# The masks of the first two ranks in a convolutional expert mixture: VectorE's comparison replaced by products on GpSimd

### What is the reference?

```python
E, K = (4, 2)
B, C, H, W = (16, 256, 64, 64)
...
x_s, x_d = (x[:, :Cs], x[:, Cs:])
h = silu(dwconv3(x_s, sw_dw) * sbn1_s + sbn1_b)
out_s = silu(conv1x1(h, sw_pw) * sbn2_s + sbn2_b)
g = jnp.mean(x_d, axis=(2, 3))
g = silu(g @ rw1.T + rb1)
logits = g @ rw2.T + rb2
probs = softmax(logits, axis=-1)
topw, topi = top_k(probs, K)
gate = sum(one_hot(topi, E) * topw[..., None], axis=1)

def expert(we, s1, b1, wd, s2, b2, wp, s3, b3):
    h = silu(conv1x1(x_d, we) * s1 + b1)
    h = silu(dwconv3(h, wd) * s2 + b2)
    return conv1x1(h, wp) * s3 + b3 + x_d
...
out_d = einsum('ebchw,be->bchw', eouts, gate)
out = conv1x1(concatenate([out_s, out_d], axis=1), pw) * bn_s + bn_b
return out + x
```

### What was edited?

GpSimd makes the two masks itself. From the rank r it takes 1-r, 2-r and 3-r in one subtraction, multiplies the last two, multiplies that with 1-r for the first mask and with r for the second, and multiplies both by constants (1/6 and 1/2), so that each is 1 at its rank and 0 at the other three. These are five more small operations on GpSimd per image, each waiting for the one before it; VectorE's comparison, and the two hand-overs between the engines around it, are gone. The numbers of the later route parts shift by five, their places in GpSimd's list are kept but for a few, and the packed constants grow by 12 columns.

```diff
-S_PLACE = S_IOTA + K * E
-S_CONV = S_PLACE + K * E
+S_RANKS = S_IOTA + K * E
+S_UNIT = S_RANKS + 3 * E
+S_CONV = S_UNIT + K * E
...
-N_DVE, N_POOL = 8, 27
-POOL_RANK, POOL_IDX, POOL_DEN, POOL_NORM, POOL_GATE_SUM = 4, 8, 9, 12, 19
+N_DVE, N_POOL = 7, 32
+POOL_IDX, POOL_DEN, POOL_NORM, POOL_GATE_SUM = 13, 14, 17, 24
...
-             ("proj", 0, 0), ("tap", 0, 3, 1), ("place", 8), ("tap", 1, 8, 1), ("tap", 0, 4, 1))
-POOL_ORDER = (("route", 8, 7), ("add", 4, 1), ("route", 13, 6), ("add", 5, 1), ("route", 0, 8), ("route", 21, 5),
-              ("route", 14, 6), ("add", 6, 1), ("route", 22, 5), ("route", 15, 6), ("route", 1, 8),
-              ("route", 2, 8), ("route", 23, 5), ("route", 3, 8), ("route", 16, 6), ("add", 7, 1), ("route", 9, 7),
-              ("add", 8, 1), ("route", 24, 5), ("route", 10, 7), ("route", 4, 8), ("route", 11, 7),
-              ("route", 5, 8), ("route", 6, 8), ("route", 25, 5), ("route", 17, 6), ("route", 12, 7),
-              ("route", 18, 6), ("route", 19, 6), ("route", 7, 8), ("add", 1, 2), ("add", 2, 2), ("route", 26, 5),
-              ("route", 20, 6), ("add", 3, 2))
+             ("proj", 0, 0), ("tap", 0, 3, 1), ("tap", 1, 8, 1), ("tap", 0, 4, 1))
+POOL_ORDER = (("route", 13, 7), ("add", 4, 1), ("route", 18, 6), ("add", 5, 1), ("route", 0, 8), ("route", 26, 5),
+              ("route", 19, 6), ("add", 6, 1), ("route", 27, 5), ("route", 20, 6), ("route", 1, 8),
+              ("route", 2, 8), ("route", 28, 5), ("route", 3, 8), ("route", 21, 6), ("add", 7, 1),
+              ("route", 14, 7), ("add", 8, 1), ("route", 29, 5), ("route", 15, 7), ("route", 4, 8),
+              ("route", 5, 8), ("route", 6, 8), ("route", 7, 8), ("route", 8, 8), ("route", 9, 8),
+              ("route", 16, 7), ("route", 10, 8), ("route", 11, 8), ("route", 30, 5), ("route", 22, 6),
+              ("route", 17, 7), ("route", 23, 6), ("route", 24, 6), ("route", 12, 8), ("add", 1, 2), ("add", 2, 2),
+              ("route", 31, 5), ("route", 25, 6), ("add", 3, 2))
 SP_ORDER = (("unshuffle_conv", 1), ("unshuffle_sconv", 1), ("load_res", 1), ("store", 0, 0), ("load_slots", 3),
             ("fetch", 8), ("load_sum", 11), ("store", 1, -2), ("fill_slots", 3), ("load_xd", 6))
...
+        rank_left = sb("rank_left", [3, E])
+        rank_rest = sb("rank_rest", [E])
...
                 elif part == 4:
-                    pool.wait_ge(dve_route, N_DVE * i_static + 6)
+                    tt(rank_left[:], stat[:, S_RANKS:S_RANKS + 3 * E].rearrange("p (s e) -> p s e", s=3),
+                       rank[:].unsqueeze(1).broadcast_to([P, 3, E]), ALU.subtract)
+                elif part == 5:
+                    tt(rank_rest[:], rank_left[:, 1, :], rank_left[:, 2, :], ALU.mult)
+                elif part in (6, 7):
+                    tt(hit[:, part - 6, :], rank_rest[:], rank_left[:, 0, :] if part == 6 else rank[:], ALU.mult)
+                elif part == 8:
+                    tt(hit[:], hit[:], stat[:, S_UNIT:S_UNIT + K * E].rearrange("p (s e) -> p s e", s=K), ALU.mult)
+                elif part == 9:
                     tt(idx_terms[:], hit[:], stat[:, S_IOTA:S_IOTA + K * E].rearrange("p (s e) -> p s e", s=K), ALU.mult)
-                elif part == 5:
+                elif part == 10:
                     halves(idx_terms2[:], idx_terms[:])
...
+                elif part == 13:
                     pool.wait_ge(act_zsilu, i_static + 1)
                     tt(den[:], zed[:], zsilu[:], ALU.subtract)
-                elif part == 9:
+                elif part == 14:
+                    pool.wait_ge(dve_route, N_DVE * i_static + 6)
+                    tt(prob[:], zsilu[:], rden[:], ALU.mult)
+                elif part == 15:
...
-            def place(k):
-                i_static = k // CHUNKS
-                dve.wait_ge(pool_route, N_POOL * i_static + POOL_RANK)
-                nc.vector.tensor_tensor(hit[:], rank[:].unsqueeze(1).broadcast_to([P, K, E]),
-                                        stat[:, S_PLACE:S_PLACE + K * E].rearrange("p (s e) -> p s e", s=K),
-                                        ALU.is_equal).then_inc(dve_route, 1)
...
-    packed[:, S_PLACE:S_PLACE + K * E] = np.repeat(np.arange(K, dtype=np.float32), E)[None, :]
+    packed[:, S_RANKS:S_RANKS + 3 * E] = np.repeat(np.arange(1, 4, dtype=np.float32), E)[None, :]
+    packed[:, S_UNIT:S_UNIT + K * E] = np.repeat(np.array([1 / 6, 1 / 2], np.float32), E)[None, :]
```

More of the change, by code:

```diff
@@ L458, in halves @@
                     tt(dst, src[..., 0:n], src[..., n:2 * n], ALU.add)
-                if part not in (0, 4, 8, 9, 12, 16):
+                if part not in (0, 13, 14, 17, 21):
                     pool.wait_ge(pool_route, done + part)
@@ L473, in route @@
                 elif part == 4:
-                    pool.wait_ge(dve_route, N_DVE * i_static + 6)
+                    tt(rank_left[:], stat[:, S_RANKS:S_RANKS + 3 * E].rearrange("p (s e) -> p s e", s=3),
[7 more added lines that the diff above has]
+                elif part == 9:
                     tt(idx_terms[:], hit[:], stat[:, S_IOTA:S_IOTA + K * E].rearrange("p (s e) -> p s e", s=K), ALU.mult)
-                elif part == 5:
+                elif part == 10:
                     halves(idx_terms2[:], idx_terms[:])
-                elif part == 6:
+                elif part == 11:
                     halves(idx_f[:].unsqueeze(2), idx_terms2[:])
-                elif part == 7:
+                elif part == 12:
                     if i_static >= 1:
@@ L485, in route @@
                     nc.gpsimd.tensor_copy(idx[:], idx_f[:]).then_inc(pool_route, 1)
-                elif part == 8:
+                elif part == 13:
                     pool.wait_ge(act_zsilu, i_static + 1)
                     tt(den[:], zed[:], zsilu[:], ALU.subtract)
-                elif part == 9:
-                    pool.wait_ge(dve_route, N_DVE * i_static + 7)
[L491 to L507, removed]
@@ new lines, in route @@
+                elif part == 14:
+                    pool.wait_ge(dve_route, N_DVE * i_static + 6)
+                    tt(prob[:], zsilu[:], rden[:], ALU.mult)
+                elif part == 15:
+                    halves(prob2[:], prob[:])
+                elif part == 16:
+                    halves(norm[:], prob2[:])
+                elif part == 17:
+                    pool.wait_ge(pool_route, done + 15)
+                    tt(gate_terms[:], hit[:], both(prob[:]), ALU.mult)
+                elif part == 18:
+                    halves(gate_terms2[:], gate_terms[:])
+                elif part == 19:
+                    halves(gate_raw[:].unsqueeze(2), gate_terms2[:])
+                elif part == 20:
+                    tt(gate_all[:], gate_terms[:, 0, :], gate_terms[:, 1, :], ALU.add)
+                elif part == 21:
+                    pool.wait_ge(pool_route, done + 20)
+                    pool.wait_ge(dve_route, N_DVE * i_static + 7)
@@ L508, in route @@
                     tt(gate[:, par, :], gate_raw[:], rnorm[:].broadcast_to([P, K]), ALU.mult)
-                elif part == 17:
+                elif part == 22:
                     tt(gate_all[:], gate_all[:], rnorm[:].broadcast_to([P, E]), ALU.mult)
-                elif part == 18:
+                elif part == 23:
                     if i_static >= 2:
@@ L514, in route @@
                     halves(gate_sum[:, par, :], gate[:, par, :])
-                elif part == 19:
+                elif part == 24:
                     tt(fb_terms[:], b3_out[:], gate_all[:].unsqueeze(1).broadcast_to([P, 2, E]), ALU.mult)
-                elif part == 20:
+                elif part == 25:
                     halves(fb_terms2[:], fb_terms[:])
-                elif part == 21:
+                elif part == 26:
                     halves(fb_sum[:].unsqueeze(2), fb_terms2[:])
-                elif part == 22:
+                elif part == 27:
                     if i_static >= 2:
@@ L525, in route @@
                     tt(fbias[:, par, :], fb_sum[:], stat[:, S_BNB:S_BNB + 2], ALU.add)
-                elif part in (23, 24):
-                    s = part - 23
+                elif part in (28, 29):
+                    s = part - 28
                     pool.wait_ge(sel_in[par], 16 * K * (i_static // 2 + 1))
@@ L531, in route @@
                 else:
-                    s = part - 25
+                    s = part - 30
                     if i_static >= 2:
@@ L799, in step @@
                         compare(k + lag)
-                    elif name == "place" and last_chunk(k + lag):
-                        place(k + lag)
                     elif name == "invert" and last_chunk(k + lag):
```

### What did one profiled run look like?

The page is one execution under the profiler, slowest core; times in us unless marked ns, Lnnn a source line. Parts: engine busy times, 40 slices in busy tenths (PEclk is TensorE's granted clock), DMA queues, the critical chain, the costliest instruction groups (busy, mean ns, idle before and its releaser), DMA issues.

```text
span 1781.8 us, 33418 instructions
## 1 busy us (share of the span) xinstructions
PE 1720.2 (97%) x11684; PEld 783.1 (44%) x11684; DVE 1596.3 (90%) x1476; ACT 1571.9 (88%) x1890; POOL 1292.4 (73%) x948
## 2 busy tenths in 40 slices
PE   4799999999999999999999999999999999999997
PEld 1344444444444444444444444444444444444443
DVE  1899989999999999999999999999989999899995
ACT  4999999999999999989989999998998999888972
POOL 1877777777767777777777777777777777777772
PEclk9999999999999999999999999999999999999999
DMA  6756767767776776767667676776767668666552
GB/s 219 235 198 208 250 219 232 226 220 231 226 237 211 239 231 208 247 220 233 219 217 242 220 235 219 236 223 218 240 218 238 221 206 251 200 215 206 185 182 107
DMA packets 207671, 391.45 MB, mean 220 GB/s; under 512 B 23056, under 2 KB 154128, under 8 KB 199312
## 3 DMA queue, kind: packets, MB, share of 16 engines
q1 hardware_dynamic: 207504, 389.31, 68.6%
HBM read 185.80 MB, written 67.11 MB: 142 GB/s over the span
## 4 chain that ended last, share of the span: by engine, by line
PE 79%; DVE 12%; issue 5%; ACT 2%; DMA 1%; SPq 0%; POOL 0%; DVEq 0%; ACTq 0%; POOLq 0%
PE mm L911 22%; PE mm L833 20%; PE mm L899 19%; PE mm L847 13%; DVE acc L759 7%; PE mm L871 5%; DVE hit L725 2%; DVE out_d L772 1%; DVE x_res L785 1%; DMA x_sum<-x 1%; ACT prod L616 1%; ACT h L589 0%; PE mm L929 0%; DMA sel<-experts 0%; ACT h L639 0%
## 5 line engine op out<-in xcount | busy, mean ns | idle before, releaser
L442 POOL TENSOR_TENSOR part_sum<-part_sum,prod 128x1008 f32<-128x1008 f32 (+3 forms) x512 | 1189.7, 2324 | 418.4 <-ACT prod L616 393.1
L759 DVE SCALAR_TENSOR_TENSOR acc<-h,sel,acc 128x1008 f32<-128x1008 f32 (+3 forms) x1024 | 1249.7, 1259 | 16.2 <-ACT h L589 7.0
L616 ACT ACTIVATE prod<-h,sel 128x1008 f32<-128x1008 f32 (+3 forms) x512 | 569.4, 1126 | 0.0
L833 PE MATMUL mm<-x_d,sel 128*128 128x512 f32 x1024 | 486.6, 599 | 19.6 <-DMA sel<-experts 10.5
L899 PE MATMUL mm<-h,proj_w 128*128 128x512 f32 x1024 | 458.2, 601 | 4.1 <-ACT h L639 3.0
L833 PEld LDWEIGHTS mm<-x_d,sel 128*128 128x128 f32 x1024 | 194.6, 192 | 270.3 <-issue 206.7
L589 ACT ACTIVATE h<-mm,sel 128x1024 f32<-128x1024 f32 x192 | 230.7, 1202 | 81.8 <-PE mm L833 81.7
L899 PEld LDWEIGHTS mm<-h,proj_w 128*128 128x128 f32 x1024 | 190.0, 190 | 235.3 <-issue 232.6
L911 PE MATMUL mm<-out_s,pw_s 128*128 128x512 f32 x512 | 247.8, 606 | 6.6 <-ACT out_s L665 4.2
L911 PE MATMUL mm<-out_d,pw_s 128*128 128x512 f32 x512 | 241.9, 595 | 0.0
L639 ACT ACTIVATE h<-acc,sel 128x1024 f32<-128x1024 f32 x128 | 154.0, 1203 | 28.5 <-DVE acc L759 28.5
(11 more groups left out here) (61 smaller groups left out, 869.1 us busy)
## 6 DMA issues: line engine op xcount, KB each, us to landing
x_slot<-xs SPq DMA_DIRECT2D x64, 1056.0 KB, 5.6
h_slot<-h_rows SPq DMA_DIRECT2D x512, 132.0 KB, 2.7
x_sum<-x SPq DMA_DIRECT2D x64, 512.0 KB, 6.7
x_d<-x SPq DMA_DIRECT2D x64, 512.0 KB, 4.3
h<-conv_out SPq DMA_DIRECT2D x256, 128.0 KB, 2.5
h2s<-sconv_out SPq DMA_DIRECT2D x256, 128.0 KB, 2.0
x_res<-x SPq DMA_DIRECT2D x64, 512.0 KB, 3.9
out<-x_res SPq DMA_DIRECT2D x64, 512.0 KB, 2.9
```

Source lines behind the costliest of these rows:

```text
L442: nc.gpsimd.tensor_tensor(total, total, prod[:, (n - 1) % PRODS, rows, x0:x1], ALU.add).then_inc(pool_add, 1)
L616: nc.scalar.activation(dst[:, r0 - ROWS * c:r1 - ROWS * c, x0:x1], h[:, POOL_BLOCK, r0 + dy:r1 + dy, x0 + dx:x1 + dx], ACT.Copy, scale=wei ...
L759: nc.vector.scalar_tensor_tensor(dst, src, w, dst, ALU.mult, ALU.add).then_inc(dve_tap[b], 1)
L833: mmul = nc.tensor.matmul(ps[:, HALF * n:HALF * (n + 1)], weights(par, b // 2, X_EXP + P * (b % 2), P), x_d[:, par, ROWS * c + ROWS // 2 * ...
```

### How long did it take before?

| What | Before |
|---|---|
| Median of three executions | 1784.42 us |
| Profiled execution: its own time, its span | 1783.66 us, 1781.8 us |
| TensorE matmuls (PE) busy | 1720.2 us, 97% |
| VectorE (DVE) busy | 1596.3 us, 90% |
| ScalarE (ACT) busy | 1571.9 us, 88% |
| GpSimd (POOL) busy | 1292.4 us, 73% |
| The masks on VectorE, 128x8, 16 times | 30.0 us, 1878 ns in the mean |
| TensorE granted clock, mean | 0.995 |

### Faster or slower?

Run time went down by 0.67%.

The kernel after takes 1772.05 us (median of 6 executions, 1771.42 to 1772.54) against 1784.22 us before (6 executions, 1783.16 to 1785.23). The ratio is 0.9933, with a 95% interval of 0.9923 to 0.9943: 12.2 us faster, by the interval 10.2 to 13.7 us. The profiled executions' spans differ by 1781.8 - 1770.4 = 11.4 us.

What follows compares the result with a forecast made beforehand. The prediction took TensorE to bound the kernel: 1784.4 us, less 9.3 for its stalls, plus 1.2 lost at the start, gave 1776.3 us, with a range of 1774.5 to 1779.5.

Steps and rivals of the forecast that it cites:

- the price of the stops: TensorE's 14 waits for VectorE's x_res, once per image, at most 0.7 us each, were put at 9.3 us in all.
- The stall should vanish whole: Taking the 2.03 us comparison off VectorE, three times the 0.7 us stall, should remove TensorE's wait for x_res completely.
- At most 9.3 us are to be had: Gain limited to TensorE's 14 listed waits between 100 and 1700 us; 1.3 us of each comparison only becomes VectorE idle time.
- it waits for only one thing: Between 100 and 1700 us TensorE was said to wait only for VectorE's x_res, 14 times, 9.3 us in all.
- About 1.2 us are lost once at the start: Five added operations lengthen GpSimd's rank to idx_terms chain from 0.48 to about 1.6 us, delaying the first weights.
- GpSimd's five operations are hidden: In steady state their 1.0 to 1.4 us per image fit in the GpSimd add's 2.32 us wait for ScalarE's product.
- strongest way to a slower kernel: GpSimd's longer burst holds up its adds, then ScalarE and TensorE: 14 stalls of 1.2 us, with the start 1792.6 us.

### Why the prediction missed its range

The prediction was 1776.3 us with a range of 1774.5 to 1779.5; the kernel takes 1772.05 us. The direction held, and so did the main mechanism, that VectorE's late release stops TensorE. The main term of the sum, the price of the stops, was too small.

**The cause of the gain.** Once per image VectorE compared the ranks with 0 and 1, a matter of 128x8 elements that held it for 2.03 us, and that made it release a PSUM buffer too late for TensorE, which bounds the kernel. Without it the kernel took 1772.05 us against 1784.22. With a like comparison put back on VectorE, its result unused and all else as changed, it took 1784.65 us, 1.0007 of the kernel before (0.9997 to 1.0016), and TensorE again stopped 14 times. With a maximum of 2.10 us in the comparison's place, which nothing of GpSimd's delays, it took 1785.84 us. Between the same two groups of matmuls near start and end it was 1633.73 us before, 1620.70 after, and 1633.68 with the comparison put back.

**"The stall should vanish whole": right.** The forecast was that the stops go away completely. Between 100 and 1700 us the profile lists no wait of TensorE's matmuls any more. The argument that 2.03 us are far more than the stall, so that the rest only becomes VectorE's idle time, held as well: with an operation of 1.12 us at that place the kernel took 1771.7 us, as fast as without; with one of 2.10 us 1785.84 us. About 1.1 us of the 2.03 were slack, where 1.3 had been forecast.

**"At most 9.3 us are to be had": the step that failed.** This took the idle time that the profile shows for TensorE, 14 times 0.67 us, as the whole price of the stops. Removing them gave 13.03 us, 0.93 us each. Most of the difference lies in how idle time is told: the block of four matmuls ahead of the stop is drawn as 1.98 us long, while the block behind it, when nothing holds it, starts 1.81 us after that block's start (1.72 us behind most others). From start to start it was 2.65 us before and 1.81 us after, so the stop cost 0.84 us, of which only the 0.67 us behind the drawn end show as idle. The page of the profile says that ends of matmuls are modelled. The Trainium skill, page "Perfetto Trace Analysis", section "Tensor Engine Instruction (MATMUL, LD_WEIGHTS)", says likewise that the end is computed from the instruction's size and a delay and not observed; the trace agrees, in that 0.84 us of lost time shows as 0.67.

The other 0.07 us went through ScalarE. The late VectorE also held an activation of ScalarE by 0.44 us, and that in turn held the block ahead of the stop: it started 1.79 us after its predecessor, and 1.72 us in the kernel after. No row of the matmuls' waits names this one, because the gap is hidden under the drawn length of the block before it. The rows of TensorE's weight loads do name it: the load of that block waited 0.73 us for ScalarE's activation, and 0.24 us, the usual idle time between two loads, in the kernel after. With the maximum of 2.10 us in the comparison's place the listed stop stayed at 0.67 us, while this earlier gap grew from 0.07 to 0.14 us and the loss of an image to 0.98 us. The prediction's "it waits for only one thing" was read from the rows of the matmuls alone and was not quite true.

**"About 1.2 us are lost once at the start": mechanism right, size a little small.** The chain from the rank to the index is 1.21 us longer (1.69 us in place of 0.48), the weights' fetch is issued 1.23 us later, and the first matmul that needs them starts 1.34 us later; by the first projection it is 1.58 us. The chain's part is steady. From the router's logit matmul to the issue of the fetch it was 4.79 us before, and 5.98 to 6.02 us in the five profiled kernels with the longer chain: the kernel after, and four that differ from it only by one more VectorE operation per image. The fetch's part is not: from its issue to the first expert matmul it was 6.22 us before, 6.33 after, and between 5.5 and 6.2 us in the other four. Together, from the logit matmul to the first expert matmul, it was 11.01 us before, 12.35 us after, and between 11.5 and 12.2 us in the other four. So 0.5 to 1.3 us are lost up to the first expert matmul, and 0.9 to 2.7 us up to the first projection, with one execution of each kernel; the 1.6 us of the sum below is what this one execution lost. That the kernel with the comparison put back has a median 1.5 us above the kernel before agrees, though the interval of its ratio (0.9997 to 1.0016) just includes no difference at all.

**"GpSimd's five operations are hidden": right, with less to spare than thought.** They take 5 times 0.28 us, and in the image at 920 us the add behind them still waits 0.49 us for its product, where it waited 2.32 us before.

**The sum.** With the stops at 13.0 us and the start at 1.6 us the gain is 11.4 us, the difference of the spans (1781.8 and 1770.4 us). The measured times differ by 12.2 us, and 11.4 lies within their interval of 10.2 to 13.7 us. The prediction's gain, 9.3 - 1.2 = 8.1 us, had the stops 3.7 us too small and the start 0.4 us too small. Its strongest way to a slower kernel, GpSimd's burst holding up its adds, didn't come about.

### What carries over to other kernels?

Price a stop of TensorE from start to start: compare the distance between the two blocks around it with the distance of the same blocks in a step without it, and look one or two blocks ahead for a small widening too, and at the waits of the weight loads. The idle time in the table of the matmuls' waits was too low here, 0.67 us of 0.93, a factor of 1.4.

If a small operation on VectorE takes far longer than it does elsewhere (2.03 us, and 0.17 us with GpSimd idle) and ends together with a GpSimd operation, it was mostly waiting, although the profile counts it as busy. Before it is moved to another engine, look for a form or a place where it isn't held; and count its cost only beyond the slack of the step, which here was about 1.1 us of 2.03.

### What did the runs show of the hardware?

A comparison of 128x8 on VectorE with both inputs in SBUF took 2.03 us (median of 16) while GpSimd's add of 128x1008 ran, and with it put back it ended at 922.93 us, within 0.03 us of that add's end (922.90 us), in the one image compared; at the start of the kernel before, with GpSimd idle, the same instruction took 0.17 us. In the second image of the kernel before it began during an earlier add, took 1.40 us and ended at 63.52 us, about where that one did (63.5 us, an estimate from the 2.33 to 2.36 us of single adds). A maximum over 8 elements, with one input, took 0.15 us at that very place in every image. Comparisons of 128x16 with one input in PSUM, made while GpSimd added, took 0.17 us. VectorE's 955 taps of the kernel before between 100 and 1700 us, whose second tensor lies in PSUM, never took over 1.29 us, though GpSimd's adds ran beside many of them. The Trainium skill, page "SBUF — State Buffer", section "Who interferes with whom", has the rule for it: a VectorE instruction with two SBUF inputs contends with a GpSimd instruction that reads SBUF, and the one that comes second waits for the other to finish. The runs agree where VectorE comes second; no run here has GpSimd come second. That the held comparison also costs GpSimd anything was not seen: with it put back two adds took 4.82 us, as without.
